# Making a third column block of the layer-1 weight product while its chunks land, in a two-layer adapter and expert kernel

## What was changed

Three column blocks instead of two are multiplied as the chunks land, so each chunk's first transfer carries 1032 columns instead of 904, and the rest transfer 128 per chunk instead of 256. Only chunk 0 stays in plain fp32. Within a chunk the third block's low passes come after those of the first two. The PSUM banks of the preparation are dealt out anew, so that the bias product must wait for its bank. The fourth block takes the third's place in the order, the adapter products G1 are divided in two by chunks, with the turns of layer 0 between the halves, and the first layer-0 scoring of pair 1 comes ahead of layer 1 of pair 0. On the queue the stack transfers go ahead of the load of x for pair 2.

```diff
-    NFIRST = NCAT + HB
+    FIRST = 3
+    NFIRST = NCAT + FIRST * P
...
-        F_M1 = ((2, 0), (3, 1), (7, 8), (11, 12))
-        F_M0, F_M0_LAST, F_G0 = 4, 5, 6
-        F_G1 = 9
-        BANK_OF = (5, 7, 4, 6, 1, 3, 0, 4, 5, 4, 5, 6, 7)
+        F_M1 = ((2, 0), (3, 1), (5, 4), (9, 10))
+        F_M0, F_M0_LAST, F_G0 = 6, 7, 8
+        F_G1 = 11
+        BANK_OF = (5, 7, 4, 6, 0, 2, 1, 3, 0, 6, 7, 4, 5)
...
-        M1_LOW_AT = ((3, 1), (4, 2), (5, 6), (7, 8))
+        M1_LOW_AT = ((3, 1), (4, 2), (6, 5), (7, 8))
...
-        EXACT = ((0, 1), (0, 0), (2, 1))
-
-        FIRST = 2
+        EXACT = ((0, 1), (0, 0))
...
-            load_x(2)
             sp.wait_ge(zeroed, Z_G1_STACK)
...
                                  ).then_inc(g1_stacked[k], 16)
+            load_x(2)
...
             low_m1(0, 1)
             low_m1(1, 1)
+            low_m1(0, 0)
+            low_m1(1, 0)
             place_a0(0, 0)
             place_a0(1, 1)
-            low_m1(0, 0)
-            low_m1(1, 0)
+            low_m1(2, 1)
+            low_m1(2, 0)
...
-                bank = banks[BANK_OF[F_G0]]
+                bank = fill(F_G0)
                 pe.wait_ge(w0_bias_placed, 2)
...
-                for piece, n in split:
+                for chunks, (piece, n) in itertools.product((range(FIRST - 1), range(FIRST - 1, FIRST)), split):
                     a, b = BLOCKS[n]
                     pe.wait_ge(cat1_w1_low, 2 * (k - 1) + piece + 1)
-                    for c in range(FIRST):
+                    for c in chunks:
...
-            def multiply_lora_b1(n):
+            def multiply_lora_b1(n, chunks):
...
-                for k in range(KC):
+                for k in chunks:
...
-                if q > 0 and side == 1:
-
-                    pe.wait_ge(x1_summed, 2 * q)
+                if side == 1:
+                    if q == 0:
+                        pe.wait_ge(*low_of(F_M1[2][0]))
+                    else:
+
+                        pe.wait_ge(x1_summed, 2 * q)
...
-            multiply_w1(2, 0)
+            multiply_w1(3, 0)
             pe.wait_ge(m0_copied, 1)
             score0(0, 0)
             score0(0, 1)
-            multiply_w1(2, 1, range(KC // 2))
+            early, late = range(KC // 2), range(KC // 2, KC)
+            multiply_w1(3, 1)
             pe.wait_ge(ident_rounded, 1)
             turn_u0(0, 0)
             turn_u0(0, 1)
-            multiply_w1(2, 1, range(KC // 2, KC))
+            multiply_lora_b1(0, early)
             pe.wait_ge(g0_ready, 1)
             adapt0(0, 0)
             adapt0(0, 1)
-            multiply_lora_b1(0)
+            multiply_lora_b1(0, late)
+            multiply_lora_b1(1, early)
             pe.wait_ge(const_step, 6)
             turn_gated0(0, 0)
             turn_gated0(0, 1)
-            multiply_lora_b1(1)
+            multiply_lora_b1(1, late)
             pe.wait_ge(exp_b0_low, 1)
             ffn0(0)
-            pe.wait_ge(cat1_w1_low, W1_LOW_ALL + 1)
-            multiply_w1(3, 0)
+            score0(1, 0)
 
             pe.wait_ge(*low_of(F_G1 + 1))
-            side1(0, 0, range(KC - 1))
-            multiply_w1(3, 1)
+            side1(0, 0, range(KC))
...
             for p in range(PAIRS - 1):
                 q = p + 1
-                score0(q, 0)
-                side1(p, 0, range(KC) if p > 0 else range(KC - 1, KC))
                 if p > 0:
+                    score0(q, 0)
+                    side1(p, 0, range(KC))
                     turn_gated1(p - 1, 1)
                 score0(q, 1)
```

More of the change, by code:

```diff
@@ L1 @@
+import itertools
 from contextlib import ExitStack
@@ L354, in _ @@
                 exp_b0_s[HIGH][:, :, :].rearrange("p c n -> p (c n)")).then_inc(exp_b0_low, 1)
-            low_m1(2, 0)
             pool.wait_ge(lora1_gathered, 16 * B)
@@ L358, in _ @@
             place_a1(1, 1)
-            low_m1(2, 1)
+            low_m1(3, 0)
             place_next_a0(1)
-            low_m1(3, 0)
             low_m1(3, 1)
@@ L467, in multiply_lora_b1 @@
                 bank = fill(F_G1 + n)
-                for k in range(KC):
+                for k in chunks:
                     last = products(bank[:, 0:b - a], [t[:, k, :, :].rearrange("p r b -> p (r b)") for t in lora_b1_s],
                                     [t[:, k, a:b] for t in cat1_w1_s], k == 0, k == KC - 1)
-                last.then_inc(prep_filled, 1)
+                if chunks[-1] == KC - 1:
+                    last.then_inc(prep_filled, 1)
             def score0(q, side):
@@ L599, in _ @@
             turn_gated0(0, 1)
-            multiply_lora_b1(1)
+            multiply_lora_b1(1, late)
             pe.wait_ge(exp_b0_low, 1)
             ffn0(0)
-            pe.wait_ge(cat1_w1_low, W1_LOW_ALL + 1)
-            multiply_w1(3, 0)
+            score0(1, 0)
             pe.wait_ge(*low_of(F_G1 + 1))
-            side1(0, 0, range(KC - 1))
-            multiply_w1(3, 1)
-            early, late = range(KC // 2), range(KC // 2, KC)
+            side1(0, 0, range(KC))
             for p in range(PAIRS - 1):
                 q = p + 1
-                score0(q, 0)
-                side1(p, 0, range(KC) if p > 0 else range(KC - 1, KC))
                 if p > 0:
+                    score0(q, 0)
+                    side1(p, 0, range(KC))
                     turn_gated1(p - 1, 1)
@@ L768, in _ @@
             high_m1(1, 0)
+            high_m1(2, 1)
+            high_m1(2, 0)
             filled(F_M0)
@@ L780, in _ @@
                  ).then_inc(lora_b1_high, 1)
-            high_m1(2, 0)
+            high_m1(3, 0)
             high_u0(0, 0)
@@ L785, in _ @@
             copy_u0t(0, 1)
-            high_m1(2, 1)
+            high_m1(3, 1)
             for n, (a, b) in enumerate(BLOCKS):
@@ L795, in _ @@
             high_x1(0, 1)
-            high_m1(3, 0)
-            high_m1(3, 1)
             for p in range(PAIRS - 1):
@@ L1063, in _ @@
                 low_w1(2 * KC - 1 + n, slice(0, KC), a, a + P)
+            sum_m1(2, 1)
+            sum_m1(2, 0)
             dve.wait_ge(*high_of(F_M0_LAST))
@@ L1066, in _ @@
             low_g0()
-            sum_m1(2, 0)
+            sum_m1(3, 0)
             dve.wait_ge(lora_b1_high, 1)
@@ L1072, in _ @@
             low_u0(0, 1)
-            sum_m1(2, 1)
+            sum_m1(3, 1)
             route0(0)
@@ L1083, in _ @@
             low_x1(0, 1)
-            sum_m1(3, 0)
-            sum_m1(3, 1)
             dve.wait_ge(exp_b1_high, 1)
```

## What the kernel has to compute

```python
# x: (8, 128, 512) fp32; per sequence b one adapter is chosen by itok
def layer0(x):                       # cond: weight, bias, adapter A[label], B; ffn: 8 experts, top 1
    c = x @ W0.T + b0 + 0.5 * (x @ A0[label]) @ B0.T
    gate = one_hot(top1(c @ route.T)) * top1_value
    return x + (gate[..., None] * (c @ A.T)) @ Bw
def layer1(x):                       # cond: W1, adapter A1[label], B1[label]; ffn: 8 experts, top 2 + base
    c = x @ W1 + (x @ A1[label]) @ B1[label]
    combine = normalised_top2(softmax(c @ W_router.T))
    return x + (combine[..., None] * (c @ A_stack.T)) @ B_stack * 2 + c @ W_base.T + b_base
out = layer1(layer0(x))
```

## The kernel as it stood

| what | value |
|---|---|
| time, median of 3 runs | 89.87 us (89.81 to 90.45) |
| the profiled execution's own time | 90.52 us |
| its span in the trace | 88.7 us |
| TensorE busy | 84.8 us (96%), 578 matmuls |
| VectorE busy | 54.0 us (61%) |
| ScalarE busy | 33.1 us (37%) |
| GpSimd busy | 24.3 us (27%) |
| the chain that ended last, by engine | PE 83%, DMA 7%, DVE 3% |
| granted TensorE clock | 1.00 in every stretch |
| DMA | 10.90 MB, 256 GB/s in the first 8 us, 320 GB/s from 8 to 20 us |

### Its profile

The page is one execution under the profiler, slowest core; times in us unless marked ns, Lnnn a source line. Parts: engine busy times, 40 slices in busy tenths (PEclk is TensorE's granted clock), DMA queues, the critical chain, the costliest instruction groups (busy, mean ns, idle before and its releaser), DMA issues.

```text
span 88.7 us, 1709 instructions
## 1 busy us (share of the span) xinstructions
PE 84.8 (96%) x578; PEld 81.9 (92%) x578; DVE 54.0 (61%) x206; ACT 33.1 (37%) x94; POOL 24.3 (27%) x51
## 2 busy tenths in 40 slices
PE   6999999999999999999999999999999999999960
PEld 6969699999999999999999999999999999999950
DVE  0005899469355943348499377659549389548770
ACT  5073976964226621331343240316130405122110
POOL 7998003799960013504000200400200200000000
PEclk9999999999999999999999999999999999999999
DMA  2999999661461099900007403030003011000305
GB/s 34 326 336 377 401 400 372 190 216 63 116 141 38 0 272 235 179 10 4 0 0 172 183 7 118 0 118 0 0 0 126 0 54 68 4 0 0 118 34 202
DMA packets 7019, 10.90 MB, mean 123 GB/s; under 512 B 738, under 2 KB 4322, under 8 KB 7010
## 3 DMA queue, kind: packets, MB, share of 16 engines
q1 hardware_dynamic: 7010, 10.80, 38.5%
HBM read 7.70 MB, written 2.10 MB: 110 GB/s over the span
## 4 chain that ended last, share of the span: by engine, by line
PE 83%; DMA 7%; DVE 3%; SPq 1%; ACT 1%; issue 1%
PE acc L388 47%; PE layer L482 10%; DMA cat_w_n<-in_cat_w_dram 7%; PE layer L388 6%; PE bank_x_u L388 3%; PE layer L421 3%; PE acc L457 2%; PE acc L547 2%; DVE cat_w_s L835 1%; PE bank_gated L376 1%; PE layer L376 1%; PE bank_gated L421 1%; PE layer L381 1%; PE bank_x_u L430 1%; PE acc L553 1%; DVE y L1034 1%
## 5 line engine op out<-in xcount | busy, mean ns | idle before, releaser
L388 PE MATMUL acc<-m_b,x_t 128*128 128x408 f32 x84 | 17.7, 354 | 0.0
L388 PEld LDWEIGHTS acc<-m_b,x_t 128*128 128x128 f32 x84 | 15.1, 188 | 0.0
L388 PE MATMUL acc<-m_a,x_t 128*128 128x256 f32 x84 | 12.2, 284 | 0.0
L388 PEld LDWEIGHTS acc<-m_a,x_t 128*128 128x128 f32 x84 | 11.2, 189 | 0.1
L835 DVE TENSOR_TENSOR cat_w_s<-cat_w_n,cat_w_s 128x512 fp32r<-128x512 f32 (+2 forms) x9 | 5.9, 691 | 7.9 <-ACT cat_w_s L700 7.9
L482 PE MATMUL layer<-m,x_t 128*128 128x168 f32 x64 | 10.3, 306 | 0.0
L322 POOL CAST m_b<-lora_g 128x64 fp32r<-128x64 f32 x8 | 1.9, 238 | 28.9 <-PE acc L388 28.9
L482 PEld LDWEIGHTS layer<-m,x_t 128*128 128x128 f32 x64 | 9.4, 190 | 0.1
L700 ACT ACTIVATE x_t<-x_f 128x512 fp32r<-128x512 f32 x8 | 5.1, 632 | 8.4 <-DVE x_f L921 8.2
L388 PE MATMUL acc<-cat_w_s 128*128 128x392 f32 (+1 forms) x48 | 8.2, 316 | 0.0
L388 PEld LDWEIGHTS acc<-cat_w_s 128*128 128x128 f32 x48 | 7.3, 188 | 0.0
(11 more groups left out here) (114 smaller groups left out, 161.8 us busy)
## 6 DMA issues: line engine op xcount, KB each, us to landing
x_t<-in_x_turned_dram SPq DMA_DIRECT2D x4, 512.0 KB, 4.2
cat_w_n<-in_cat_w_dram SPq DMA_DIRECT2D x4, 452.0 KB, 5.4
out_dram<-y SPq DMA_DIRECT2D x7, 256.0 KB, 2.0
w_cat_n<-in_w_cat_dram SPq DMA_DIRECT2D x4, 340.5 KB, 8.0
g_stack<-g SPq DMA_DIRECT2D x3, 196.0 KB, 4.9
cat_w_n<-in_cat_w_dram SPq DMA_DIRECT2D x1, 512.0 KB, 8.9
lora_a_g<-in_lora_a_dram SPq DMA_DIRECT2D x8, 64.0 KB, 2.0
exp_b_n<-in_exp_b_dram SPq DMA_DIRECT2D x1, 512.0 KB, 8.1
```

The costliest lines, as they stand in the source:

```text
L388: last = pe.matmul(dst, left[a], right[b], start=start and n == 0, stop=stop and n == 2, skip_group_check=True)
```

## Forecast, written ahead of the run

TensorE was taken to bound the kernel nearly everywhere. A first-stage gain of 0.67 us, less a wait of about 0.28 us and perhaps 0.1 us at layer 1, was put at net about 0.4 us: 89.45 us, range 88.8 to 90.1 us.

## Measured

The edit cost 0.57% of the run time.

| what | before | after |
|---|---|---|
| time, median of 20 runs each | 90.09 us (89.56 to 90.61) | 90.59 us (90.15 to 91.5) |
| the profiled execution's own time | 90.52 us | 90.68 us |
| its span | 88.7 us | 88.9 us |
| TensorE busy | 84.8 us | 84.9 us |
| the chain that ended last | PE 83%, DMA 7%, DVE 3% | PE 93%, DVE 2%, ACT 1% |

The change made the kernel slower: ratio 1.0057, 95% interval 1.0033 to 1.0082, about 0.5 us. The two profiled executions lie only 0.16 us apart: that of before was a long one, 0.43 us above its median, and that of after is near its own.

The account below looks back on a forecast made before the run.

Parts of the forecast that it names:

- the size of the first stage's waits: First stage: 7.77 us of work in 8.65 us, so 0.88 us of waiting; filling it gains 0.67 us.
- the 3.38 us that was forecast: Chunk 0 in plain fp32 with three column blocks: 1.5 x 2.25 = 3.38 us.
- the mechanism: First stage: with so much work per chunk the splits should keep ahead, and the waits close.
- The give-back: Behind the first stage: a wait of about 0.28 us at the gates, perhaps another 0.1 us at layer 1.
- its second part: Start of layer 1, behind 1.14 us of scoring instead of 2.13 us of weights: perhaps another 0.1 us lost.
- The wait at the gates: Ahead of the layer-0 expert products: 0.72 us of adapter work covers VectorE's low halves, a wait of about 0.28 us.
- The 1.00 us from the turn to the low halves: At the adapter gates: VectorE's low halves were ready at 27.60 us, 1.00 us after the turn.
- the 0.4 us: Whole kernel: net gain of about 0.4 us after what is given back.
- the 0.5 us: Rival for larger transfers and splits alone: first product 0.3 us later or more, time 0.5 us or more over; no chance given.
- The bias product: Slower way: longer splits and third-block sums delay it and layer 1 by 1.5 us together, about 91.0 us; slower by over 1%: 0.14.
- The stack transfers: On the queue: they were off the path and stay there; no size given.

## Review

### Why the prediction was wrong

The prediction said that work moved into the first stage's waits would win 0.67 us, that dividing the adapter products would give 0.28 us back and the start of layer 1 another 0.1 us, and that the kernel would take 89.45 us. It took 90.59 us, beside 90.09 us before. The first stage here is the time in which the chunks of the layer-1 weights land and are multiplied.

**Main cause.** The moved and divided work had been the cover for later latencies, and the first stage had less to give for it. With half of the 256-column adapter product, 0.72 us of work, left between the turned gates and the expert products, TensorE waits 0.40 us behind that work for VectorE's low halves; before, 1.43 us of work covered them but for 0.09 us. Two runs show that this decides the sign. With only the adapter products put back undivided (and half of the fourth block's 256-column part ahead of the adapter step in their place), the changed kernel took 90.29 us beside 90.26 us of the kernel before, ratio 0.9991 (0.9964 to 1.0018). With only the 256-column product divided, the kernel before went to 90.50 us, ratio 1.0034 (1.0007 to 1.0060).

**The step that failed: the size of the first stage's waits.** The prediction took 0.88 us of waiting from one trace and counted on a gain of 0.67 us. In the pair of profiles the gain was 0.35 us, and in the medians it didn't make up for the losses behind it. Four things were wrong with that step.

- It subtracted a start of the timeline (4.41 us) from a start of the chain (13.06 us). On the timeline the stage ended at 12.90 us: 0.16 us of the waiting was not there.
- Between the plain fp32 products of chunk 0 and the low passes of chunk 1 about 0.3 us go by in every trace, waits or not: 9.04 - 7.86 = 1.18 us in the changed kernel for 0.89 us of high passes. The added work did not fill that.
- What was left, 0.45 us, is not in every run. In the profiled run chunk 2 landed at 8.43 us; in another run with the same transfers it came at 7.65 us, and these waits were 0.08 us. With larger transfers alone, TensorE at the lower clock for much of chunk 0, there were none. The profiled execution took 90.52 us, where the median of the kernel before was 90.09 us. How many runs hold such waits is not shown.
- The 2.25 us of chunk 0 were scaled by 1.5 as if they were all work, but 0.34 us of them were mostly a wait for ScalarE's halves: with three more products of zeros ahead of chunk 0, a later start, the same products took 1.91 us. In the changed kernel chunk 0 took 2.97 us at the upper clock level, with the same late start, and 3.28 us in the profiled run, where its first records ran at the lower one. So the 3.38 us that was forecast came close by chance.

In the traces of the changed kernel the first stage has no waits for splits, so the mechanism was right: the waits closed. But a stage that is full of work pays what the waits had hidden. In the pair of profiles the waits were worth 0.79 us (the stage took 8.49 us before, and 7.70 us with the late start, where it did not wait). Of these the changed kernel paid 0.31 us for the lower clock in chunk 0 (11.53 us, and 11.22 us with the late start) and 0.17 us for the later landing of chunk 0 (4.58 against 4.41 us), and about 0.35 us was left (16.46 to 16.11 us for the same work). With both kernels started late and no waits in either, the gain was 0.15 us (13.31 + 3.56 = 16.87 to 16.72 us).

**The give-back was seen; its second part was too small.** The start of layer 1 behind 1.14 us of scoring was forecast to cost 0.1 us; in the traces it costs 0.27 us, mainly a wait for the low half of x1, layer 0's result. That term was read from traces and not taken away alone in a run. The wait at the gates was forecast at 0.28 us, and the change added 0.31 us; that close hit is in part luck. The 1.00 us from the turn to the low halves was again a difference of two views (26.60 us of the chain, 27.60 us of the timeline). On the timeline the adapter products had started at 26.35 us, 1.25 us ahead of the low halves. In the changed kernel that distance was 0.97 us (30.02 to 30.99 us), as ScalarE rounded the 392-column adapter product at 29.37 us, ahead of the turn, and no longer between the turn and the gates' high halves (26.41 us before).

**The sum and its base.** The prediction's own terms, 0.67 - 0.28 - 0.1, leave 0.29 us, not the 0.4 us that it went on with. And it started from 89.87 us, the median of three runs; that of twenty is 90.09 us, 0.22 us more.

**What was right.** The larger transfers did not cost the 0.5 us: alone they gave 1.0019 (0.9994 to 1.0043). The bias product did not have to wait for its bank; it follows the products of the layer-0 weights without a gap. The stack transfers stayed off the path: the chain of the changed kernel has no transfer among its larger parts.

**What stays open.** How much of the 0.5 us comes from the clock at the start. When TensorE reaches its upper level varies from run to run. The kernel before can hide a late rise behind its waits: with larger transfers alone chunk 0 took 2.83 us for 2.25, and the stage ended 0.07 us later. A first stage without waits pays it in full: with the undivided products it ended 0.69 us later in a run where chunk 0 took 4.14 us for 3.28. That traced run was the longest of twelve, 90.88 us; five of the twelve took 89.77 to 89.88 us, less than 28 of the 29 runs of the kernel before beside them. So in a part of its runs the kernel with the filled stage and undivided products was faster than the kernel before; that the clock makes the difference is not shown. Adding three products ahead of chunk 0 cost the kernel before 0.54 us and the changed one 0.32 us, with too much spread to settle it.

### What to carry to other kernels

Work that waits its turn off the critical path may be the cover of a latency further on; before it is moved, price the latency that it leaves bare, as well as the wait that it fills. Read a wait of some tenths of a microsecond from more than one execution, and check where the profiled execution's own time lies in the spread: one that is 0.4 us over the median can hold waits that other runs lack. Take both ends of a stretch from the same view. And expect a stretch that is filled with work to show what its waits had hidden, such as a late rise of the clock.

### What the hardware showed that was not expected

- The first four fp32 records of 256 columns at the start took 1.87, 1.17 and 0.86 us in three runs: the changed kernel with undivided products, the changed kernel, and the changed kernel with three more products of zeros ahead. 0.86 / 4 = 0.215 us each is the upper clock level, 2.4 GHz; in the first run single records stood 0.42 us apart (5.42 to 5.84 us), the lower level, 1.2 GHz. TensorE had worked on products of zeros since 0.78 us in all three, and the first two issue the same products up to there. The clock rose during chunk 0 or ahead of it, at another time in each run, though the granted clock reads 1.00 in every stretch up to 8 us of the first two. The Trainium skill, "TensorE: Matmul & The Clock Gate", Part 1, says that the point of this transition varies from run to run for the same kernel; the first two of these traces agree.
- VectorE's 512-column subtraction took 2.15 us where a GpSimd subtraction of 1.29 us had begun 0.01 us ahead of it, and 1.05 us in the changed kernel. The Trainium skill, "SBUF — State Buffer", section "SBUF: two separate sides", says that a VectorE instruction with two inputs from SBUF and a GpSimd instruction that reads SBUF exclude each other at a shared port, whoever starts first holding it for its whole instruction. The 1.10 us added here agree with most of GpSimd's 1.29 us.
- Three landings of the same transfer of chunk 2 in the kernels with 904 columns per chunk were 8.43, 7.98 and 7.65 us: 0.8 us of spread, more than the 0.67 us that the first stage was forecast to win.
